# Filling the edge arrays beside the counting, weights on ScalarE's queue, and a coarser sort by source

## The chip, the cores and the metric

The kernel runs on one core of one Trainium2 chip. The metric is the device time of one execution in microseconds (us); the median of three runs is compared. The engines are TensorE (PE, with its weight loads as PEld), VectorE (DVE), ScalarE (ACT), GpSimd (POOL) and SyncE (SP), which issues most DMAs.

## The reference

Four graph layers run on 3125 nodes of 160 features and 53125 edges with a source `src` and a destination `dst`. Layer 0 sums messages by source, the others by destination:

```python
# layer 0
xs, xv = s[dst], v[dst]
tp = concatenate([w0 * xs, w3 * dots, ...])
agg = segment_sum(tp, src, num_segments=N) / 32
# layers 1 and 3
xs, xv = f_s[edge_src], f_v[edge_src]
agg = segment_sum(edge_feat, edge_dst, num_segments=n)
```

Layer 2 is an attention whose maximum and sums go by `dst` too. Within a segment the order of the edges changes nothing but the order of a float32 sum. `src` is in random order; the edges come sorted by `dst`.

## The kernel before

The edges are padded to 53248: 416 chunks of 128, or `TURNS` = 52 turns of eight chunks (`OCT`). The nodes are 25 tiles of 128. A key (k = 0 is the source, k = 1 the destination) splits into its tile `hi` and its place in the tile `lo`. Before the layers run, the kernel sorts the edges twice into DRAM arrays: `sorted_s` (69 floats a row, by source) and `sorted_d` (32 floats a row, by destination). Each tile gets whole slots of 512 rows, so that an edge layer can work slot by slot: it gathers node rows, forms messages and adds them into their tile with a one-hot matmul made from `lo` (column 0 of the row; a filler row holds a value that matches no lane). Rows of one tile may therefore stand in any order inside it.

The stages that the change touches run one behind the other, each a block that ends in a barrier of all engines:

- **prepare** (L98): SP loads the keys and edge vectors (L125 to L128). VectorE clears the two fill tiles (L158 to L162), makes constants from POOL's three iotas (L145 to L147), squares the vectors (L172, L173), and converts keys (L176 to L188). ScalarE takes a square root (L152). SP writes the fill tiles eight times each over `sorted_s` and `sorted_d` (L134), then four rows of keys (L138, L139), and waits for all of them.
- **weights** (L1911): SP issues 33 loads (L1938 to L1947). VectorE waits for all, scales them in place (L1960 to L1966); a single small product runs on TensorE (L1953).
- **count_nodes** (L205): in each turn, for k = 0 and then 1, VectorE waits until TensorE has used the last one-hots of this k (`used`), and writes `hot_hi` (L198, 8 x 26 columns) and `hot_lo` (L200, 8 x 128 columns). TensorE waits for both (`hot`) and adds eight products into a 26 x 128 table of counts (L253). Each k has one buffer of one-hots. Then the counts are turned into first rows (`start`), slots and the like (L282 to L333).
- **place_edges** (L336): for each octet and k, DMAs broadcast the key and tile rows, VectorE makes one-hots (`hots`: L198, L200, and the turned one-hot `place_hot_t` at L455). TensorE keeps a running table of the next free row (L440, copied out by ScalarE at L422) and looks rows up (L442). VectorE counts equal keys ahead of each edge in its chunk (L471), picks the looked-up row (L479), and adds both to a row number (L489). POOL then scatters 128 payload rows with each of 832 indirect DMAs (L523). SP loads the payload (L396) once the scatters that used its buffer have landed (`placed`).

Layer 0 (`edge_layer` "l0", L595) reads `sorted_s` and gathers from `table0` by the destination that stands in each row.

`signals` (L78) makes a stage's semaphores; at its end they are cleared and a barrier follows. The lists of instructions below print a semaphore by the name under which its number was first made, so that "prep_filled" in the counting loop is `used1`.

Of the kernel before, what the change touches and what calls it, by code (L numbers as in the profile page):

```python
# [13 lines left out]
P = 128  # L14
# [11 lines left out]
G = 4  # L26
# [71 lines left out]
def prepare(nc, d, s):  # L98

    with signals(nc) as signal, ExitStack() as ctx:  # L100
        def sb(name, shape, dt=F32):
# [12 lines left out]
        fill = [sb(f"fill{k}", [P, G * SLOTS // 8, (WS, WD)[k]]) for k in range(2)]  # L114
# [4 lines left out]
               for n in ("iota_done", "keys_in", "consts_in", "filled", "made", "rows_made", "stored", "vec3_in", "squared", "rooted")}  # L119
        block = ctx.enter_context(nc.Block())  # L120

        @block.sync
        def _(sp):
            for k in range(2):
                sp.dma_start(kcol_i[k][:, :], d.key_cols[k]).then_inc(sem["keys_in"], 16)  # L125
                sp.dma_start(krow_i[k][:, :], d.key_rows[k]).then_inc(sem["keys_in"], 16)

            sp.dma_start(vec3[:, :, :], d.vec3).then_inc(sem["vec3_in"], 16)  # L128
            sp.wait_ge(sem["filled"], 5)
            stores = 0  # L130
            for k, table in enumerate((d.sorted_s, d.sorted_d)):
                view = table.rearrange("(a p r) w -> a p (r w)", a=8, p=P)
                for a in range(8):
                    sp.dma_start(view[a], fill[k][:, :, :].rearrange("p r w -> p (r w)")).then_inc(sem["stored"], 16)  # L134
                    stores += 1
            sp.wait_ge(sem["rows_made"], 4)
            for k in range(2):
                sp.dma_start(d.keyrow[k].rearrange("(r x) -> r x", x=512), krow[k][:, :]).then_inc(sem["stored"], 16)  # L138
                sp.dma_start(d.hirow[k].rearrange("(r x) -> r x", x=512), hrow[k][:, :]).then_inc(sem["stored"], 16)  # L139
                stores += 2  # L140
            sp.wait_ge(sem["stored"], 16 * stores)

        @block.gpsimd
        def _(pool):
            pool.iota(diff[:, :], [[1, P]], base=0, channel_multiplier=-1).then_inc(sem["iota_done"], 1)  # L145
            pool.iota(lane[:, :], [[1, P]], base=0, channel_multiplier=0).then_inc(sem["iota_done"], 1)
            pool.iota(part[:, :], [[0, 1]], base=0, channel_multiplier=1).then_inc(sem["iota_done"], 1)  # L147

        @block.scalar
        def _(act):  # L150
            act.wait_ge(sem["squared"], 1)
            act.activation(norm[:, :], norm2[:, :], ACT.Sqrt).then_inc(sem["rooted"], 1)  # L152

        @block.vector
        def _(dve):
            made = Steps(dve, sem["made"])
            for k in range(2):
                dve.memset(fill[k][:, :, :], 1.0).then_inc(sem["filled"], 1)  # L158
            dve.wait_ge(sem["filled"], 2)
            dve.memset(fill[0][:, :, 1], 0.0).then_inc(sem["filled"], 1)  # L160
            dve.memset(fill[1][:, :, 1], 0.0).then_inc(sem["filled"], 1)
            dve.memset(fill[1][:, :, 30], 0.0).then_inc(sem["filled"], 1)  # L162
# [42 lines left out]
def count_nodes(nc, s):  # L205

    with signals(nc) as signal, ExitStack() as ctx:
# [127 lines left out]
def place_edges(nc, d, s):  # L336
# [3 lines left out]
    with signals(nc) as signal, ExitStack() as ctx:  # L340
# [23 lines left out]
        for n in ("tiles_in", "keys_in", "pay_in", "hot", "row_ready", "placed"):  # L364
            for k in range(2):
                for u in range(2):
                    sem[n, k, u] = signal(f"place_{n}{k}{u}")
        passed = signal("place_passed")
# [5 lines left out]
        def _(sp):  # L374
            def tiles(u, t, first):
                at = bass.ds(sp.snap((2 * t + u) * (OCT * P)), OCT * P)
                for k in range(2):
                    if not first:
                        sp.wait_ge(sem["hot", k, u], t * 3)
# [3 lines left out]
            def keys(u, t, first):  # L383
                at = bass.ds(sp.snap((2 * t + u) * (OCT * P)), OCT * P)
                for k in range(2):
# [3 lines left out]
                    sp.dma_start(krow[k][u][:, :], d.keyrow[k][at].partition_broadcast(P)).then_inc(sem["keys_in", k, u], 16)  # L389
# [35 lines left out]
        def _(pe):  # L425
            for k in range(2):
                pe.matmul(count[k], s.ident[0:HI, 0:HI], s.start[k][:, :], start=True, stop=False,
                          skip_group_check=True).then_inc(sem["count_added", k], 1)
            with pe.Fori(0, TURNS // 2) as t:
                for u in range(2):  # L430
                    for c in range(OCT):
                        for k in range(2):
                            turn = 2 * t + u
                            if c == 0:
                                pe.wait_ge(sem["hot", k, u], (t + 1) * 3)
# [4 lines left out]
                            pe.matmul(count[k], hot_hi[k][u][:, c, :], hot_lo[k][u][:, c, :], start=False, stop=False,  # L440
# [6 lines left out]
        def _(dve):  # L447
# [10 lines left out]
            def rank(u, t):  # L458
                turn = 2 * t + u
                for half in range(2):  # L460
                    for k in range(2):
# [6 lines left out]
                        for c in range(4 * half, 4 * half + 4):  # L468
                            key = s.key[k][:, bass.ds(turn * OCT + c, 1)]
# [6 lines left out]
                        for c in range(4 * half, 4 * half + 4):  # L476
                            lo = s.lo[k][:, bass.ds(turn * OCT + c, 1)]
# [25 lines left out]

            hots(0, 0)
# [10 lines left out]
        def _(pool):  # L515
            with pool.Fori(0, TURNS // 2) as t:
# [1394 lines left out]
def weights(nc, ctx, d, s):  # L1911

    w = {n: ctx.enter_context(nc.sbuf_tensor(f"w_{n}", list(shape), F32)) for n, shape in WEIGHTS.items()}
# [17 lines left out]
    with signals(nc) as signal, ExitStack() as inner:  # L1931
        loaded, steps, gated = (signal(f"weights_{n}") for n in ("loaded", "steps", "gated"))
        block = inner.enter_context(nc.Block())
        ones = sum(n in ("gamma_s", "beta_s", "gamma_v", "alpha_dot") for n in WEIGHTS)

        @block.sync
        def _(sp):
            for n in WEIGHTS:  # L1938
                src = d.weights[n]
                cols = WEIGHTS[n][1]  # L1940
                if n == "first_s":
                    sp.dma_start(w[n][:, 0:128], src).then_inc(loaded, 16)
                elif n in ("gamma_s", "beta_s", "gamma_v", "alpha_dot"):
                    sp.dma_start(w[n][:, :], src.partition_broadcast(P)).then_inc(loaded, 16)
                else:
                    sp.dma_start(w[n][:, :], src).then_inc(loaded, 16)
            sp.dma_start(s.attr[:, :], d.attr).then_inc(loaded, 16)  # L1947
# [195 lines left out]
```

## Time and profile before

| What | Value |
|---|---|
| Time, median of 3 runs | 6238.39 us (6224.42 to 6240.1) |
| The profiled execution's own time | 6237.28 us |
| Its span (first to last instruction) | 6235.4 us |
| Busy: PE / DVE / ACT / POOL | 80% / 75% / 46% / 64% of the span |
| Granted TensorE clock, mean | 0.94 |
| DMA | 607.37 MB, mean 97 GB/s |

Busy shares are means over stages with different limits; the stages above take the first 1437 us of the span, and are best read one by one. "Idle before" in a row is the engine's idle time just ahead of that row, with what ended it; "issue" stands for no wait that the profile shows. SPq and DVEq rows are what a sequencer does itself: issuing a DMA, register arithmetic.

### The profile page before, as it was taken

The numbers are of one execution on the slowest core, as the hardware profiler recorded it, in microseconds if no ns is written. First come the engines' busy times: TensorE is split into PE (matmuls) and PEld (weight loads), VectorE is DVE, ScalarE is ACT, GpSimd is POOL, SyncE is SP. The second block draws the span as 40 slices with busy tenths as digits, with TensorE's granted clock in tenths as the row PEclk, the third lists the DMA queues.
The fourth block names the chain that finished last, engine by engine and source line by source line (L and its number), as shares of the span: only waits on it lengthen the run. The fifth ranks groups of instructions, "written<-read, shape, count | busy, mean of one in ns | idle before, by whom it ended". The sixth has DMA issues, their size and how long they took to land. (4 is left out here: it accounts for less than half of the span.)

```text
span 6235.4 us, 118391 instructions
## 1 busy us (share of the span) xinstructions
PE 5007.7 (80%) x27459; PEld 3675.1 (59%) x27459; DVE 4649.8 (75%) x14945; ACT 2859.5 (46%) x9291; POOL 4010.3 (64%) x3603
## 2 busy tenths in 40 slices
PE   2776666656999978888779999999999677788886
PEld 1544444433555565555558888888888555555555
DVE  4966666653888849999657877778777577589995
ACT  0021111115899843333347777777777322233332
POOL 0177777774777627777268888878888133277773
PEclk9999999999999979999879999999999766699998
DMA  5133333333555624444323333333333244244444
GB/s 204 35 92 94 97 95 93 92 83 92 131 132 135 122 71 111 112 113 111 70 74 81 83 83 84 85 81 85 84 83 85 53 121 122 79 110 113 111 112 79
DMA packets 561349, 607.37 MB, mean 97 GB/s; under 512 B 250982, under 2 KB 457606, under 8 KB 558966
## 3 DMA queue, kind: packets, MB, share of 16 engines
q0 software_dynamic: 160448, 249.58, 19.5%
q1 hardware_dynamic: 400822, 356.85, 19.0%
q8 instruction: 35, 0.57, 0.0%
q14 instruction: 44, 0.36, 0.0%
HBM read 416.70 MB, written 197.97 MB: 99 GB/s over the span
## 5 line engine op out<-in xcount | busy, mean ns | idle before, releaser
L647 POOL DMA_INDIRECT l_nodes<-table,l_pay x1536 | 1525.9, 993 | 744.7 <-issue 402.3
L735 PE MATMUL pair<-l_msg,l_hot 128*128 128x384 f32 (+1 forms) x3072 | 1202.7, 537 | 190.3 <-DVE l_msg L805 167.1
L671 ACT ACTIVATE l_scaled<-l_nodes,l_pay 128x160 f32<-128x160 f32 x2560 | 858.1, 415 | 910.3 <-DMA l_nodes<-table,l_pay 698.4
L1360 POOL DMA_INDIRECT att_there<-table2s,att_pay x512 | 820.0, 1602 | 285.6 <-issue 174.4
L735 PEld LDWEIGHTS pair<-l_msg,l_hot 128*128 128x128 f32 x3072 | 576.2, 198 | 619.8 <-issue 432.4
L1360 POOL DMA_INDIRECT att_here<-table2d,att_pay x512 | 560.6, 1095 | 156.1 <-issue 155.8
L442 PE MATMUL pair<-now,place_hot_t 26*128 26x128 f32 x1664 | 658.2, 497 | 0.0
L422 ACT ACTIVATE now<-pair 26x128 f32<-26x128 f32 x832 | 222.2, 267 | 889.7 <-PE pair L440 889.7
L523 POOL DMA_INDIRECT sorted_s<-place_pay,sorted_row x416 | 411.6, 990 | 310.8 <-issue 310.8
L523 POOL DMA_INDIRECT sorted_d<-place_pay,sorted_row x416 | 476.1, 1145 | 126.8 <-issue 126.8
L440 PE MATMUL pair<-place_lo,place_hi 128*26 128x128 bf16 x832 | 234.1, 281 | 330.3 <-DVE place_picked L479 272.2
L442 PEld LDWEIGHTS pair<-now,place_hot_t 26*128 26x128 f32 x1664 | 413.0, 306 | 95.9
L1515 PE MATMUL pair<-w_second_v,att_m_t 128*128 128x32 f32 x3072 | 420.6, 274 | 0.0
L1515 PEld LDWEIGHTS pair<-w_second_v,att_m_t 128*128 128x128 f32 x3072 | 392.0, 195 | 0.0
L440 PEld LDWEIGHTS pair<-place_lo,place_hi 128*26 128x26 bf16 x832 | 81.5, 98 | 522.4 <-issue 521.2
L1817 PE MATMUL pair<-sum_msg,sum_hot 128*128 128x164 f32 x1024 | 270.9, 432 | 134.6 <-DVE sum_msg L1839 134.5
L725 PE MATMUL pair<-w_paths,l_hid 64*128 64x192 f32 (+1 forms) x3072 | 371.8, 361 | 1.2 <-DVE l_hid L811 1.2
L1796 POOL DMA_INDIRECT agg<-sum_acc,sum_out_row x128 | 143.2, 1119 | 356.6 <-DVE sum_acc L1852 351.8
L770 DVE TENSOR_SCALAR l_hot<-lane,l_pay 128x128 f32<-128x128 f32 x1536 | 349.5, 297 | 0.0
L1592 DVE TENSOR_TENSOR att_spread_a<-att_vec_a,att_late 128x384 f32<-128x384 f32 x128 | 71.5, 559 | 364.6 <-ACT att_sig L1390 364.6
L1817 PEld LDWEIGHTS pair<-sum_msg,sum_hot 128*128 128x128 f32 x1024 | 227.3, 279 | 178.0 <-DVE sum_msg L1839 178.0
L725 PEld LDWEIGHTS pair<-w_paths,l_hid 64*128 64x128 f32 x3072 | 250.4, 188 | 77.2 <-issue 47.3
(342 smaller groups left out, 12378.0 us busy)
## 6 DMA issues: line engine op xcount, KB each, us to landing
krow<-keyrow SPq DMA_DIRECT2D x104, 512.0 KB, 5.1
agg<-l_acc SPq DMA_DIRECT2D x256, 192.0 KB
value<-att_value SPq DMA_DIRECT2D x128, 320.0 KB, 2.5
sum_value<-value SPq DMA_DIRECT2D x128, 320.0 KB
agg<-l_acc SPq DMA_DIRECT2D x128, 240.0 KB
l_nodes<-table,l_pay POOLq DMA_INDIRECT x1536
sorted_s<-fill SPq DMA_DIRECT2D x8, 2208.0 KB
l_pay<-sorted_s SPq DMA_DIRECT2D x128, 138.0 KB
```

Source lines behind the costliest of these rows:

```text
L422: act.activation(now[k][(c + 1) % 2][:, :], count[k], ACT.Copy).then_inc(sem["count_copied", k], 1)
L440: pe.matmul(count[k], hot_hi[k][u][:, c, :], hot_lo[k][u][:, c, :], start=False, stop=False, skip_group_check=True).then_inc(sem["count_ad ...
L442: pe.matmul(look[k][c // 4][:, c % 4 * P:(c % 4 + 1) * P], hot_t[k][u][:, c * P:(c + 1) * P], now[k][c % 2][:, :], start=True, stop=True, ...
L523: pool.indirect_dma_start(out=table, out_offset=bass.IndirectOffsetOnAxis(ap=row[k][u][:, c:c + 1], axis=0), in_=pay[k][u][:, c, :], in_of ...
L647: pool.indirect_dma_start(out=nodes[b][:, g, :], out_offset=None, in_=table, in_offset=bass.IndirectOffsetOnAxis(ap=pay[b][:, g, 1:2].bitc ...
L671: act.activation(scaled[j.mod(2)][:, g, i, :], nodes[b][:, g, :], ACT.Copy, scale=y).then_inc(scaled_made, 1)
L725: mm = pe.matmul(w_ps[j.mod(2)][:, g, 0:nw], hid[j.mod(2)][h * CS:(h + 1) * CS, m * P:(m + 1) * P], w2[h * CS:(h + 1) * CS, :], start=True ...
L735: mm = pe.matmul(sum_ps[j.mod(2)], hot[j.mod(2)][:, g, :], msg[j.mod(2)][:, g, :], start=(g == 0), stop=(g == G - 1))
L770: st.did(dve.tensor_scalar(hot[h][:, g, :], lane, pay[b][:, g, 0:1], None, ALU.is_equal))
L1360: pool.indirect_dma_start(out=rows[:, g, :], out_offset=None, in_=table, in_offset=bass.IndirectOffsetOnAxis(ap=pay[j.mod(4)][:, g, at:at ...
L1515: mm = pe.matmul(heads[:, :, 16 + 8 * i:24 + 8 * i], mt[:, P * (i + 1):P * (i + 2)], wt["second_v"], start=True, stop=True, skip_group_che ...
L1817: mm = pe.matmul(sum_ps[b], hot[b][:, g, :], msg[b][:, g, :], start=(g == 0), stop=(g == G - 1))
```

## The change

The fill tiles move to POOL in the first stage and live on until the placement ends. Their 16 stores are issued by SP in `count_nodes`, with nobody waiting there; POOL waits for all 16 (`fill_stored`) just ahead of its first scatter. The weight loads are issued by ScalarE in the first stage, behind the square root, and the stage `weights`, which now only waits and scales, stands behind `count_nodes`. For k = 0 the sort key is the tile alone: the one-hot of `lo` is a constant with a one in column 0, made once for each of the two stages; the row of keys, the compared key and the picked column follow.

```diff
@@ prepare @@
-            sp.wait_ge(sem["filled"], 5)
-            stores = 0
-            for k, table in enumerate((d.sorted_s, d.sorted_d)):
...
-                    sp.dma_start(view[a], fill[k][:, :, :].rearrange("p r w -> p (r w)")).then_inc(sem["stored"], 16)
             sp.wait_ge(sem["rows_made"], 4)
...
+            sp.wait_ge(s.rows_stored, 64)
 
         @block.gpsimd
...
+            for k in range(2):
+                pool.memset(s.fill[k][:, :, :], 1.0).then_inc(sem["filled"], 1)
+            pool.wait_ge(sem["filled"], 2)
+            pool.memset(s.fill[0][:, :, 1], 0.0).then_inc(sem["filled"], 1)
...
         @block.scalar
             act.activation(norm[:, :], norm2[:, :], ACT.Sqrt).then_inc(sem["rooted"], 1)
+            load_weights(act, d, s, w)
 
         @block.vector
-            for k in range(2):
-                dve.memset(fill[k][:, :, :], 1.0).then_inc(sem["filled"], 1)
...
@@ onehots @@
+    if k == 0:
+        return (a,)
     b = dve.tensor_tensor(hot_lo[:, :, :], spread(s.lo[k][:, cols], 2, P), spread(s.lane[:, :], 1, OCT),
                           ALU.is_equal)
@@ count_nodes @@
+        @block.sync
+        def _(sp):
+            for k, table in enumerate((d.sorted_s, d.sorted_d)):
+                view = table.rearrange("(a p r) w -> a p (r w)", a=8, p=P)
+                for a in range(8):
+                    sp.dma_start(view[a], s.fill[k][:, :, :].rearrange("p r w -> p (r w)")).then_inc(s.fill_stored, 16)
...
-            pe.wait_ge(sem["zeroed"], 1)
+            pe.wait_ge(sem["zeroed"], 2)
...
-                    pe.wait_ge(sem[f"hot{k}"], (t + 1) * 2)
+                    pe.wait_ge(sem[f"hot{k}"], (t + 1) * (1, 2)[k])
...
             dve.memset(zero[:, :], 0.0).then_inc(sem["zeroed"], 1)
+            dve.tensor_scalar(hot_lo[0][:, :, :], spread(s.lane[:, :], 1, OCT), 0.0, None, ALU.is_equal
+                              ).then_inc(sem["zeroed"], 1)
@@ place_edges @@
+                    row_of = (d.hirow[0], d.keyrow[1])[k]
+                    sp.dma_start(krow[k][u][:, :], row_of[at].partition_broadcast(P)).then_inc(sem["keys_in", k, u], 16)
...
-                            pe.matmul(count[k], hot_hi[k][u][:, c, :], hot_lo[k][u][:, c, :], start=False, stop=False,
+                            pe.matmul(count[k], hot_hi[k][u][:, c, :], hot_lo[k][u * k][:, c * k, :], start=False, stop=False,
...
-                            key = s.key[k][:, bass.ds(turn * OCT + c, 1)]
+                            key = (s.hi[0], s.key[1])[k][:, bass.ds(turn * OCT + c, 1)]
...
+                            lo = s.lo[k][:, bass.ds(turn * OCT + c, 1)] if k else 0.0
...
+            dve.tensor_scalar(hot_lo[0][0][:, 0, :], s.lane[:, :], 0.0, None, ALU.is_equal).then_inc(sem["lane0"], 1)
             hots(0, 0)
...
         @block.gpsimd
+            pool.wait_ge(s.fill_stored, 16 * 16)
@@ program @@
-        prepare(nc, d, s)
-        wt = weights(nc, ctx, d, s)
-        count_nodes(nc, s)
-        place_edges(nc, d, s)
+        with signals(nc) as signal, ExitStack() as first:
...
+            prepare(nc, d, s, w)
+            count_nodes(nc, d, s)
+            wt = weights(nc, s, w)
+            place_edges(nc, d, s)
```

SP's first instructions before, from the load of the edge vectors on ("waits" names the semaphore that is waited for):

```order
L128 DMA vec<-vec_cols 128x1248
L134 DMA sorted_s<-fill 128x4416 [waits prep_filled]
L134 DMA sorted_s<-fill 128x4416 x7
L134 DMA sorted_d<-fill 128x2048 x8
L138 DMA keyrow<-krow_f 104x512 [waits prep_rows_made]
L139 DMA hirow<-hrow_f 104x512
L138 DMA keyrow<-krow_f 104x512
L139 DMA hirow<-hrow_f 104x512
L100 UNCONDITIONAL_BRANCH [waits prep_stored]
L1936 UNCONDITIONAL_BRANCH [waits barrier_Pool_Activation_PE_DVE_SP_release]
```

and the same place after the change:

```order
L127 DMA vec<-vec_cols 128x1248
L130 DMA keyrow<-krow_f 104x512 [waits prep_rows_made]
L131 DMA hirow<-hrow_f 104x512
L130 DMA keyrow<-krow_f 104x512
L131 DMA hirow<-hrow_f 104x512
L100 UNCONDITIONAL_BRANCH [waits rows_stored]
L234 UNCONDITIONAL_BRANCH [waits barrier_Pool_Activation_PE_DVE_SP_release]
L239 DMA sorted_s<-fill 128x4416 x8
L239 DMA sorted_d<-fill 128x2048 x8
L203 UNCONDITIONAL_BRANCH
L378 UNCONDITIONAL_BRANCH [waits barrier_Pool_Activation_PE_DVE_SP_release]
```

The 16 fill stores have moved from ahead of the rows of keys to behind the first barrier, and the end of their stage (L203) waits for no semaphore of theirs.

VectorE's counting loop before (one turn, both k; the first row waits for `used0`, the fifth for `used1`):

```order
L198 ISA [waits prep_consts_in]
L198 TENSOR_TENSOR hist_hi<-hi,lane_f 128x208
L200 REGISTER_ALU
L200 TENSOR_TENSOR hist_lo<-lo,lane_f 128x1024
L198 REGISTER_ALU [waits prep_filled]
L198 TENSOR_TENSOR hist_hi<-hi,lane_f 128x208
L200 REGISTER_ALU
L200 TENSOR_TENSOR hist_lo<-lo,lane_f 128x1024
L275 REGISTER_ALU
L275 COMPARE_AND_BRANCH
```

and after the change:

```order
L191 ISA [waits prep_consts_in]
L191 TENSOR_TENSOR hist_hi<-hi,lane_f 128x208
L191 REGISTER_ALU [waits prep_filled]
L191 TENSOR_TENSOR hist_hi<-hi,lane_f 128x208
L195 REGISTER_ALU
L195 TENSOR_TENSOR hist_lo<-lo,lane_f 128x1024
L279 REGISTER_ALU
L279 COMPARE_AND_BRANCH
```

One of the two large one-hots is gone; between the small one of k = 0 and the pair of k = 1 nothing is left but the wait for `used1`.

## Rows read from the trace of the kernel before

**Rows 1.** Stretch; busy us of PE, PEld, DVE, ACT, POOL; PEclk, DMA share, GB/s

```profile
0.00:103.69 103.69, 0.52 (x2) 0.39 (x2) 25.39 (x78) 1.83 (x2) 0.79 (x8) 1.00 0.79 306
7.00:8.00 1.00, 0.00 (x0) 0.00 (x0) 0.87 (x4) 0.00 (x0) 0.00 (x0) 1.00 0.24 95
103.95:251.81 147.86, 106.40 (x826) 78.22 (x825) 147.86 (x209) 0.00 (x0) 0.00 (x0) 1.00 0.00 0
288.06:1429.20 1141.14, 763.26 (x2435) 482.42 (x2435) 712.56 (x4022) 216.81 (x812) 887.78 (x832) 1.00 0.34 90
1500.00:2100.00 600.00, 582.00 (x2455) 318.17 (x2456) 539.12 (x1670) 543.95 (x1672) 426.49 (x446) 1.00 0.55 133
```

**Rows 2.** Timeline of the first two stages: start and duration in us

```profile
1.06 0.23 POOL L146 IOTA lane<- 128x128 int32 x1
1.75 3.74 DVE L158 MEMSET fill<- 128x4416 f32 x1 [1.75 <-PEq L2136]
8.11 8.30 SPq L134 DMA_DIRECT2D sorted_s<-fill  x8
8.79 1.46 DVE L172 TENSOR_TENSOR square<-vec 128x1248 f32<-128x1248 f32 x1
...
11.77 0.55 ACT L152 ACTIVATE norm<-norm 128x416 f32<-128x416 f32 x1 [9.73 <-DVE norm L173]
...
15.61 0.42 DVE L184 CAST hrow_f<-hrow_i 104x512 f32<-104x512 int32 x1
...
76.24 0.33 SPq L1946 DMA_DIRECT2D w_skip<-weight_skip  x1
...
91.69 0.43 SPq L1947 DMA_DIRECT2D node_attr<-node_vec  x1
95.59 0.20 DVE L1960 TENSOR_SCALAR w_out_s<-w_out_s 96x96 f32<-96x96 f32 x1 [74.40 <-DMA node_attr<-node_vec]
...
102.47 0.23 DVE L1966 TENSOR_SCALAR w_second_v<-w_second_v,w_depth_v 128x32 f32<-128x32 f32 x1
103.69 0.11 DVE L274 MEMSET zero_hist<- 128x64 uint32 x1 [0.98 <-PEq L87]
```

**Rows 3.** Timeline at the end of the counting loop, and its register instructions (ns)

```profile
250.30 0.37 DVE L198 TENSOR_TENSOR hist_hi<-hi,lane_f 128x208 bf16<-128x208 f32 x1
250.44 1.03 PE L253 MATMUL pair<-hist_lo,hist_hi 128*26 128x128 bf16 x8 [0.39 <-DVE hist_lo L200]
250.59 1.22 DVE L200 TENSOR_TENSOR hist_lo<-lo,lane_f 128x1024 bf16<-128x1024 f32 x1
...
251.86 1.03 PE L253 MATMUL pair<-hist_lo,hist_hi 128*26 128x128 bf16 x8 [0.39 <-DVE hist_lo L200]
252.93 0.28 DVE L285 COPY hist<-pair 26x128 f32<-26x128 f32 x1 [0.80 <-PE pair L253]
...
L198 DVEq ALU_OP  x52: 40/40/40, 104.1 to 250.1; - x52
```

**Rows 4.** POOL's scatters in the placement, grouped: busy us, mean ns, idle before

```profile
L523 POOL DMA_INDIRECT sorted_d<-place_pay,sorted_row x416 | 476.1, 1145 | 126.8 <-issue 126.8
L523 POOL DMA_INDIRECT sorted_s<-place_pay,sorted_row x416 | 411.6, 990 | 310.8 <-issue 310.8
```

**Rows 5.** Timeline of POOL and VectorE in the placement: one octet, and another's scatter

```profile
606.84 0.97 POOL L523 DMA_INDIRECT sorted_s<-place_pay,sorted_row  x1 [0.30 <-issue]
...
607.31 1.22 DVE L200 TENSOR_TENSOR place_lo<-lo,lane_f 128x1024 bf16<-128x1024 f32 x1
...
608.11 1.26 POOL L523 DMA_INDIRECT sorted_d<-place_pay,sorted_row  x1 [0.31 <-issue]
608.45 0.73 DVE L455 TENSOR_SCALAR place_hot_t<-hrow,part_f 26x1024 f32<-26x1024 f32 x1
...
321.85 2.91 POOL L523 DMA_INDIRECT sorted_d<-place_pay,sorted_row  x1 [0.30 <-issue]
```

**Rows 6.** The slowest group of indirect DMAs on POOL, in the attention layer

```profile
L1360 POOL DMA_INDIRECT att_there<-table2s,att_pay x512 | 820.0, 1602 | 285.6 <-issue 174.4 <-DMA att_pay<-sorted_d 109.6 <-DVE att_feat L1552 1.5
```

More of the change, by code:

```diff
@@ L113, in prepare @@
         hrow = [sb(f"hrow_f{k}", [rows, 512]) for k in range(2)]
-        fill = [sb(f"fill{k}", [P, G * SLOTS // 8, (WS, WD)[k]]) for k in range(2)]
         vec3 = sb("vec3", [P, CHUNKS, 3])
@@ L118, in prepare @@
         sem = {n: signal(f"prep_{n}")
-               for n in ("iota_done", "keys_in", "consts_in", "filled", "made", "rows_made", "stored", "vec3_in", "squared", "rooted")}
+               for n in ("iota_done", "keys_in", "consts_in", "filled", "made", "rows_made", "vec3_in", "squared", "rooted")}
         block = ctx.enter_context(nc.Block())
@@ L128, in _ @@
             sp.dma_start(vec3[:, :, :], d.vec3).then_inc(sem["vec3_in"], 16)
-            sp.wait_ge(sem["filled"], 5)
-            stores = 0
-            for k, table in enumerate((d.sorted_s, d.sorted_d)):
-                view = table.rearrange("(a p r) w -> a p (r w)", a=8, p=P)
-                for a in range(8):
-                    sp.dma_start(view[a], fill[k][:, :, :].rearrange("p r w -> p (r w)")).then_inc(sem["stored"], 16)
-                    stores += 1
             sp.wait_ge(sem["rows_made"], 4)
             for k in range(2):
[L138 to L141, printed above, removed]
+                sp.dma_start(d.keyrow[k].rearrange("(r x) -> r x", x=512), krow[k][:, :]).then_inc(s.rows_stored, 16)
+                sp.dma_start(d.hirow[k].rearrange("(r x) -> r x", x=512), hrow[k][:, :]).then_inc(s.rows_stored, 16)
+            sp.wait_ge(s.rows_stored, 64)
         @block.gpsimd
@@ L378, in tiles @@
                     if not first:
-                        sp.wait_ge(sem["hot", k, u], t * 3)
+                        sp.wait_ge(sem["hot", k, u], t * (2, 3)[k])
                         settle(sp, passed)
@@ L434, in _ @@
                             if c == 0:
-                                pe.wait_ge(sem["hot", k, u], (t + 1) * 3)
+                                pe.wait_ge(sem["hot", k, u], (t + 1) * (2, 3)[k])
                             if c % 4 == 0:
@@ L1908, with load_weights, weights @@
 }
-def weights(nc, ctx, d, s):
-    w = {n: ctx.enter_context(nc.sbuf_tensor(f"w_{n}", list(shape), F32)) for n, shape in WEIGHTS.items()}
+def load_weights(act, d, s, w):
+    for n in WEIGHTS:
+        src = d.weights[n]
+        if n == "first_s":
+            act.dma_start(w[n][:, 0:128], src).then_inc(s.weights_in, 16)
+        elif n in ("gamma_s", "beta_s", "gamma_v", "alpha_dot"):
+            act.dma_start(w[n][:, :], src.partition_broadcast(P)).then_inc(s.weights_in, 16)
+        else:
+            act.dma_start(w[n][:, :], src).then_inc(s.weights_in, 16)
+    act.dma_start(s.attr[:, :], d.attr).then_inc(s.weights_in, 16)
+def weights(nc, s, w):
     conv = 1.0 / (8 * 96 ** 0.5)
@@ L1931, in weights @@
     with signals(nc) as signal, ExitStack() as inner:
-        loaded, steps, gated = (signal(f"weights_{n}") for n in ("loaded", "steps", "gated"))
+        loaded = s.weights_in
+        steps, gated = (signal(f"weights_{n}") for n in ("steps", "gated"))
         block = inner.enter_context(nc.Block())
[L1934 to L1947, printed above, removed]
         @block.tensor
@@ L1974, in program @@
         s = memory(nc, ctx)
-        prepare(nc, d, s)
-        wt = weights(nc, ctx, d, s)
-        count_nodes(nc, s)
-        place_edges(nc, d, s)
+        w = {n: ctx.enter_context(nc.sbuf_tensor(f"w_{n}", list(shape), F32)) for n, shape in WEIGHTS.items()}
+        with signals(nc) as signal, ExitStack() as first:
+            s.fill = [first.enter_context(nc.sbuf_tensor(f"fill{k}", [P, G * SLOTS // 8, (WS, WD)[k]], F32))
+                      for k in range(2)]
+            s.fill_stored, s.rows_stored, s.weights_in = (signal(n) for n in ("fill_stored", "rows_stored", "weights_in"))
+            prepare(nc, d, s, w)
+            count_nodes(nc, d, s)
+            wt = weights(nc, s, w)
+            place_edges(nc, d, s)
         node_stage(nc, d, s, wt, -1)
```

14 lines of the change are left out of this document (6 added, 8 removed).

## The prediction

> **What bounds the kernel now.** I read the busy time by stretch first, since the shares of the whole span say nothing about stages that run one behind the other. It shows three different limits. Until the counting starts at 103.69 us no compute engine is busy for more than 25.4 us, but the DMA engines are at a share of 0.79: these two stages are transfers and waits [rows 1]. In the counting loop VectorE is busy for all of its 147.86 us, and nothing is transferred (DMA share 0.00) [rows 1]. In the placement POOL is busy for 887.78 of 1141.14 us, and the rest is 832 gaps of 0.30 us that end in no wait ("issue") [rows 4, 5]: 832 x 0.30 = 250 us, and 887.78 + 250 = 1138. POOL never waits there, so the placement lasts as long as POOL's scatters do. Layer 0, which reads the array by source, has TensorE busy for 582 of 600 us [rows 1].
>
> Then I read the timeline of the first 104 us. The reader should see that the fill stores go out at 8.11 us, that VectorE is done with all it owes the next stage's transfers at 15.61 + 0.42 = 16.0 us, and that SP's first weight load comes only at 76.24 us: 60 us are the fill landing. From 76.24 to 95.59 us 33 loads are issued and awaited, and from there to 103.69 us VectorE scales them and a barrier passes [rows 2].
>
> **The change part by part.** The sum is made against the profiled execution's own 6237.28 us, 1.1 us below the median of the runs.
>
> *First stage, shorter.* The fill stores leave it, and VectorE's two clears. The first clear alone runs from 1.75 to 5.5 us [rows 2], but the squares behind the clears also need the edge vectors, and those loads are still running in the window from 7 to 8 us (DMA share 0.24, falling) [rows 1]. So the squares start at about 7.9 instead of 8.79 us; the bounds are 7.0 and 8.79, and I take the value nearest the end of the loads. The square root starts 11.77 - 0.9 = 10.9 and ends at 11.4 us [rows 2]. Behind it ScalarE now issues 33 loads. SP's pitch for the same loads is (91.69 - 76.24) / 32 = 0.48 us [rows 2], so 33 take 15.9 us and ScalarE reaches the barrier at 27.3 us. No row shows ScalarE issuing a DMA. I bound its pitch by SP's shortest issue there, 0.33 us (22.3 us), and by twice SP's pitch (43 us), and take SP's own, since it is the same list. The others are earlier: SP has its four row stores out at 15.1 + 4 x 0.48 = 17 us, and they land a few us later, as the last weight load does by 95.59 - 92.1 = 3.5 us [rows 2]. With 1.0 us of barrier, from VectorE's last scaling at 102.7 to 103.69 us [rows 2], the counting starts at 28.3 instead of 103.69 us: **-75.4 us**.
>
> *The clears on POOL.* They cover 4416 + 2048 elements. VectorE needs 3.74 us for the first [rows 2], 0.85 ns an element. POOL's nearest row is an iota of 128 in 0.23 us, 1.8 ns an element with its start included [rows 2]. So they take 5.5 to 11.6 us and end by 13 us, below 27.3: nothing. If ScalarE's loads did not cover them they would still cost nothing until they took 14 us longer.
>
> What speaks against this part is a lock between the two engines. The rows show it: a scatter of POOL that takes 0.97 us takes 1.26 when `place_hot_t` of VectorE lies in it, and ends 0.19 us after that instruction does, while the one beside the large one-hot keeps its 0.97 [rows 5]. The Trainium skill ("SBUF — State Buffer", section "Who interferes with whom") has the rule: VectorE in a 2-port mode and GpSimd lock each other out, and whoever issues first keeps the pair for its whole instruction. By that rule VectorE's constants wait for POOL's clears; they are ready at 8 to 13 us instead of 3, and as the squares stand behind them the sum would be up to 5 us smaller (6167 us). The rows show the lock in one direction only.
>
> *Weights, moved behind the counting.* By then all loads have landed. What is left is the scaling and a barrier, 95.59 to 103.69: **+8.1 us** [rows 2].
>
> *The counting loop.* Half of the large one-hots go. One turn takes 147.86 / 52 = 2.84 us now, all of it VectorE: 2 x (0.29 + 1.13) [rows 1, 3]. Taking out one large one-hot would leave 1.7 us. But each k has one buffer, and the order of VectorE's instructions shows that only the small one-hot of k = 0 stands between the large one of k = 1 and the next wait for TensorE to let go of that buffer. So large one-hot, its eight products and the next pair now follow one another. From the rows: TensorE starts 0.05 us after the large one-hot ends (250.59 + 1.22 = 251.81, then 251.86); VectorE resumes 1.07 us after that (252.93); a register instruction of 0.04 us stands behind the wait; the small one-hot takes 0.29 to the next start, the large one 1.22 us [rows 3]. That is 2.67 us a turn, with the k = 0 work of both engines hidden inside. 52 x (2.84 - 2.67) = **-9 us**, not 59. The bounds are TensorE's own pace, 106.4 / 52 = 2.05 us (-41) and, if resuming takes 0.17 us longer than the row says, none. The constant one-hot ahead of the loop is 1024 columns: 0.73 (`place_hot_t`) to 1.22 us (the large one-hot) [rows 3, 5]; I take **+0.7**.
>
> *The fill beside the counting.* SP's 16 stores go out from 28.3 us. They took 76.24 - 8.11 = 68 us with their landing [rows 2] and end at about 97 us; the counting ends near 28.3 + 150 = 178 us. POOL's new wait stands ahead of the first scatter, which was at 288.06, where the placement's stretch begins [rows 1], and will be near 212 us. What is queued behind it on POOL are all 832 scatters, but it is met 115 us early: nothing. If the counting did not cover it, the whole 68 us would come back.
>
> *The placement.* VectorE loses one large one-hot of 1.13 us in each of 52 turns, 59 us. POOL is not waiting for VectorE [rows 4], so none of this shows, except once ahead of the first scatter, where VectorE's chain does decide: **-1.1 us**. TensorE's products, the compared rows and the scatters keep number and shape. The outer semaphores add one more clear and barrier at the end: **+1.0** by the same 1.0 us as above [rows 2].
>
> *Layer 0* gathers rows in another order. TensorE bounds it (97% busy [rows 1]): nothing.
>
> **Sum:** -75.4 + 8.1 - 9 + 0.7 - 1.1 + 1.0 = -75.7 us, 6161.6 us; against the median of the runs 6162.7. **I forecast 6162 us.** With ScalarE's pitch, the lock and the counting at their bounds it lies between 6157 and 6192 us (ScalarE -5 to +16, the lock +5, the counting up to +9; TensorE's pace is rival 1).
>
> **The rivals.**
>
> 1. *TensorE paces the counting.* If VectorE resumed before the last product has ended, the loop would come down to 2.05 us a turn, 32 us more than forecast: 6130 us. For it: the products are pipelined, their ends modelled. Against it: VectorE's copy waits 0.80 us for the last group [rows 3]. Chance 0.12.
>
> 2. *The placement's locks fall elsewhere.* POOL's pitch is 0.97 + 0.30 = 1.27 us, and VectorE's locking instruction now comes 1.13 us earlier, almost one pitch, so the pattern should nearly repeat. In all, the stretches cost 887.78 - 832 x 0.97 = 81 us now, 1.55 an octet [rows 1]. If every octet had the worst kind (2.91 instead of 0.97 us [rows 5]), it would be 1.94 x 52 = 101: 6182 us. If half of them vanished: 6122 us. Chance 0.08.
>
> 3. *VectorE's 59 us do show in the placement*: 6103 us. It needs POOL to wait for rows somewhere, and its gaps are all 0.30 us [rows 5]. Chance 0.04.
>
> 4. *The fill is not hidden*, so that the change doesn't do what it says: VectorE or TensorE run at half speed while the fill leaves SBUF, and the counting grows by the 68 us. That gives 6230 us. Against it: the large one-hot takes 1.22 us in the counting without a transfer and 1.22 in the placement beside a DMA share of 0.34 [rows 1, 3, 5]. Chance 0.05.
>
> 5. *Slower: scatters to neighbouring rows.* Sorted by tile only, the 128 rows of 276 bytes that one scatter writes go to about five adjacent rows in each of 25 tiles, instead of 128 scattered places. If such writes hinder one another until POOL is held up, the 416 scatters by source decide. At the slowest group of indirect DMAs in this trace, 1602 ns a piece [rows 6], they cost 416 x (1.602 - 0.990) = 255 us: 6417 us. It decides from 75.7 / 416 = 0.18 us a scatter on, a mean of 1.17 us. Against it: the scatters by destination already write adjacent rows of 128 bytes; their mean is 1145 ns, but the stretched ones explain it, and their plain ones take the same 0.97 us [rows 4, 5]. Chance 0.05. The Trainium skill ("DMA: Bandwidth & Descriptors", section "Specifications") says that below 512 bytes a transfer becomes a read-modify-write, which adjacent rows could make worse; both kinds of scatter have been below that all along.
>
> **How the numbers follow.** The forecast has 0.66. A measurement of this kernel can tell about 0.3%, 19 us, from no change. Faster by more: the forecast, rivals 1 to 3, and 0.02 of rival 4, 0.92. Within it: 0.03 of rival 4. Slower: rival 5, 0.05. The range goes from 6128, which takes in rival 1, to 6192, which takes in the worst of rival 2 and the forecast's own upper bound; the runs before spread over 16 us themselves.
>
> **What would show it.** Right: the counting's first instruction near 28 us, ScalarE's issues ending last in the first stage; turns of 2.67 us in the counting, VectorE idle for about 1 us in each, released by TensorE; the fill's landing inside the counting; scaling of 7 us with no wait for a load; the first scatter near 212 us, and 1141 us from there to the last. Wrong: turns of 2.1 us or below, POOL waiting for `fill_stored` or for rows, scatters by source above 1.1 us in the mean, or a first stage that ends on POOL.

## The result and the profile after

The changed kernel takes **6161.3 us** in the median (6149.85 to 6179.59), the kernel before 6233.98 us beside it: a ratio of 0.9883, 95% interval 0.9866 to 0.9899. The forecast was 6162 us. The profiled execution is the slowest of the four (6179.59 us, span 6177.5), so its stages are compared one by one. The busy time by stretch of the changed kernel: the first stage, the counting, the placement from the first scatter's start to the last one's, and 600 us of layer 0 (columns as in [rows 1]):

```profile
0.00:30.14 30.14, 0.00 (x0) 0.00 (x0) 18.78 (x27) 1.83 (x2) 6.70 (x13) 1.00 0.61 173
30.14:172.40 142.26, 98.30 (x834) 83.77 (x834) 94.36 (x161) 0.00 (x0) 0.15 (x1) 1.00 0.44 186
214.50:1359.80 1145.30, 763.58 (x2437) 482.61 (x2436) 616.64 (x3972) 216.05 (x812) 892.24 (x831) 1.00 0.34 89
1450.00:2050.00 600.00, 579.84 (x2438) 315.89 (x2437) 536.75 (x1665) 541.43 (x1664) 424.81 (x445) 1.00 0.55 132
```

The counting starts at 30.14 instead of 103.69 us. In its 142 us VectorE is now busy for 94 only, where it was busy all the time. In the placement VectorE has lost 712.56 - 616.64 = 96 us of work [rows 1], more than the 59 us of one-hots (the picks for k = 0, whose column is now a constant, take 271 ns each instead of 331), and the stage has not become shorter.

The timeline of the changed kernel's first stage, against [rows 2]:

```profile
1.31 5.51 POOL L140 MEMSET fill<- 128x4416 f32 x2
1.40 5.51 DVE L157 TENSOR_SCALAR ident<-diff 128x128 f32<-128x128 int32 x1 [0.38 <-POOL part L138]
1.54 5.44 DVE L158 TENSOR_SCALAR before<-diff 128x128 f32<-128x128 int32 x1
...
8.11 1.46 DVE L164 TENSOR_TENSOR square<-vec 128x1248 f32<-128x1248 f32 x1 [0.42 <-DMA vec<-vec_cols]
...
11.09 0.41 ACTq L1928 DMA_DIRECT2D w_skip<-weight_skip  x1
...
16.67 1.33 SPq L131 DMA_DIRECT2D hirow<-hrow_f  x1
17.02 1.52 ACTq L1928 DMA_DIRECT2D w_second_v<-weight_second_v  x1
18.57 0.94 ACTq L1928 DMA_DIRECT2D w_two_out<-weight_two_out  x1
...
28.70 0.45 ACTq L1929 DMA_DIRECT2D node_attr<-node_vec  x1
30.05 1.79 SPq L239 DMA_DIRECT2D sorted_s<-fill  x3
...
30.14 0.11 DVE L276 MEMSET zero_hist<- 128x64 uint32 x1 [9.63 <-PEq L87]
```

ScalarE's issues end last, as forecast: 33 of them from 11.09 to 29.15 us, a pitch of (28.70 - 11.09) / 32 = 0.55 us. The first goes out beside the square root and not behind it, and two take 1.52 and 0.94 us, beside and just behind SP's four row stores. Two of VectorE's constants take 5.5 us, side by side, beside POOL's clears; all constants are done by 7.7 us, and the squares end up waiting for `vec` alone.

The timeline of one counting turn of the changed kernel, and VectorE's small one-hots there, grouped (the columns of the last row: busy us, mean ns, idle before):

```profile
33.75 0.38 DVE L191 TENSOR_TENSOR hist_hi<-hi,lane_f 128x208 bf16<-128x208 f32 x1 [0.92 <-PE pair L255]
34.05 1.22 DVE L195 TENSOR_TENSOR hist_lo<-lo,lane_f 128x1024 bf16<-128x1024 f32 x1
35.18 0.37 DVE L191 TENSOR_TENSOR hist_hi<-hi,lane_f 128x208 bf16<-128x208 f32 x1
...
35.32 1.88 PE L255 MATMUL pair<-hist_lo,hist_hi 128*26 128x128 bf16 x16 [0.84 <-DVE hist_lo L195]
36.48 0.38 DVE L191 TENSOR_TENSOR hist_hi<-hi,lane_f 128x208 bf16<-128x208 f32 x1 [0.92 <-PE pair L255]
...
L191 DVE TENSOR_TENSOR hist_hi<-hi,lane_f 128x208 bf16<-128x208 f32 x104 | 38.6, 372 | 47.1 <-PE pair L255 47.1
```

A turn is 36.48 - 33.75 = 2.73 us (2.67 were forecast), and VectorE is idle for 0.92 us in each, always released by TensorE. The fill's transfers fill the same time. The DMA view of 30 to 110 us in 40 slices (2 us each): some 430 GB/s until 92 us, nothing from 96 us on, long before the placement asks for it:

```profile
GB/s 104 428 433 442 424 433 424 433 433 433 433 424 424 424 442 433 433 433 433 424 424 390 440 418 438 414 434 414 442 418 430 299 20 0 0 0 0 0 0 0
```

POOL's scatters in the changed kernel's placement, grouped as in [rows 4]: no wait but its own issue, and the scatters by source, which now go to neighbouring rows, at 1001 instead of 990 ns.

```profile
L532 POOL DMA_INDIRECT sorted_d<-place_pay,sorted_row x416 | 476.9, 1147 | 126.7 <-issue 126.7
L532 POOL DMA_INDIRECT sorted_s<-place_pay,sorted_row x416 | 416.3, 1001 | 310.6 <-issue 310.6
```

### The profile page after: what moved, and what is told of

Its sections match the earlier page's. It is cut to its first block and busy times, and to the rows that moved or that the text cites. A ratio compares the mean times of both kernels' runs of the same rounds, so it can differ in the third digit from the quotient of the medians.

```text
span 6177.5 us, 117953 instructions
## 1 busy us (share of the span) xinstructions
PE 5001.2 (81%) x27459; PEld 3683.4 (60%) x27459; DVE 4496.0 (73%) x14838; ACT 2854.7 (46%) x9291; POOL 4014.6 (65%) x3608
## 5 line engine op out<-in xcount | busy, mean ns | idle before, releaser
L532 POOL DMA_INDIRECT sorted_s<-place_pay,sorted_row x416 | 416.3, 1001 | 310.6 <-issue 310.6
```

The source lines that it names most:

```text
L532: pool.indirect_dma_start(out=table, out_offset=bass.IndirectOffsetOnAxis(ap=row[k][u][:, c:c + 1], axis=0), in_=pay[k][u][:, c, :], in_of ...
```

## The experiments

Runs of one group below share their runs of the kernel before. "First scatter" and "placement" (first scatter's start to last one's) are read from the profile of each run; they were 288.1 and 1140.2 us before, 214.5 and 1145.3 after.

**e1 to e4: parts of the change undone** (before: 6217.81 us).

e1 is the changed kernel again, without an edit.

> The changed kernel itself once more. If the 10 us that its first profile lost behind the placement are the spread of executions, this profile has other times in layer 0 (first gather of layer 0 to the first gather of the next node stage: 719.0 us before, 724.1 in the first profile after) and the first 214 us agree to 0.5 us; the median ratio is 0.987 to 0.990. If the other order of edges slows layer 0, it is again at 724 us or above.

6150.45 us, ratio 0.9892 (0.9876 to 0.9908); first scatter 214.9, placement 1148.4. From the last scatter to the end it takes 4782 us, against 4818 in the first profile after and 4807 before. Over all profiles of this study that part lies between 4774 and 4818 us whatever was edited ahead of it: differences behind the placement are spread, so parts are judged at the first scatter.

e2 takes the fill stores out of `count_nodes` and puts them back into the first stage, awaited:

```diff
@@ prepare @@
+            sp.wait_ge(sem["filled"], 5)
+            for k, table in enumerate((d.sorted_s, d.sorted_d)):
...
+                    sp.dma_start(view[a], s.fill[k][:, :, :].rearrange("p r w -> p (r w)")).then_inc(s.fill_stored, 16)
...
+            sp.wait_ge(s.fill_stored, 16 * 16)
```

> SP issues the 16 fill stores in the first stage again and waits for them there; POOL's clears, ScalarE's loads and the tile-only key stay. My theory: the fill's 68 us cover the loads, so the counting starts at about 7.4 + 68 + 1 = 76 us instead of 30.1, and everything behind it is the same: +46 us, some 6207 us. Rival (the fill is worth all of its 68 us): counting at about 98 us, +68. Rival (the fill slows the counting beside it): the turns of the counting fall below 2.72 us once the fill is gone from there.

6197.26 us, ratio 0.9957 (0.994 to 0.9974); first scatter 266.5, 51.6 us later. The counting loop, now without a transfer, is no faster: from its first small one-hot to the first copy of the counts it takes 140.5 us (82.94 to 223.48), as in the changed kernel (30.77 to 171.32). The busy time in a stretch of it:

```profile
83.10:224.60 141.50, 98.26 (x834) 83.80 (x834) 93.61 (x159) 0.00 (x0) 0.00 (x0) 1.00 0.00 0
```

So the fill hinders neither VectorE nor TensorE, and hiding it is most of the gain. It is worth 52 us and not its whole 68: ScalarE's loads keep the first stage open until 29 us anyway, and what the fill takes up to there costs nothing. The expected 46 us were short: the fill has landed at 76.6 us, 69 after its first store at 7.4, but the four rows of keys behind it keep the stage open until 81.3. ScalarE's loads, which run beside both there, are issued until 80.3 us.

e3 gives the weights their own stage back, ahead of the counting:

```diff
@@ prepare @@
-            load_weights(act, d, s, w)
@@ weights @@
+        @block.sync
+        def _(sp):
+            load_weights(sp, d, s, w)
@@ program @@
+            wt = weights(nc, d, s, w)
             count_nodes(nc, d, s)
-            wt = weights(nc, s, w)
```

> The 33 loads go back to SP and to a stage of their own between the first stage and the counting; the fill beside the counting and the tile-only key stay. My theory: the first stage then ends on VectorE at 20.5 us, the stage of the weights takes 27.4 us as before, the counting starts at about 49 us instead of 30.1, and the 8 us behind the counting go: +11 us in all, some 6172 us. Rival (the loads were worth all of their 19.4 us of issuing and landing): +19 us.

First scatter 224.7, 9.8 us later; 6150.04 us, ratio 0.9887 (0.9868 to 0.9905): in the whole time 10 us drown.

e4 puts the full sort key back, both large one-hots in counting and placement:

```diff
@@ onehots @@
-    if k == 0:
-        return (a,)
@@ place_edges @@
-                    row_of = (d.hirow[0], d.keyrow[1])[k]
+                    row_of = d.keyrow[k]
...
```

> The sort by source goes by the whole key again; the fill and the weights stay moved. My theory: a turn of the counting takes 2.84 us again instead of 2.72, +6 us up to the first scatter; the placement, which POOL bounds, differs by the stretching of scatters alone (1140 us from first to last scatter, against 1145); in all 0 to +8 us. Rival (VectorE's work counts in full): +59 us in the counting and as much in the placement. Rival (scatters to neighbouring rows are slower): the plain scatters by source are shorter than the 0.97 us of the changed kernel. Rival (edge order slows layer 0): 719 us from the first gather of layer 0 to that of the next node stage, against 724.

First scatter 223.0, 8.1 us later; placement 1144.6; 6148.41 us, ratio 0.9889 (0.9872 to 0.9906). The coarser key gives 8 us ahead of the placement and nothing in it, and layer 0 takes 713.3 us with the full key, 714.2 in e1.

**e5 to e8: what is left on the table** (before: 6218.43 us).

e5 gives the counting one-hots two buffers:

```diff
@@ count_nodes @@
-        hot_hi = [sb(f"hist_hi{k}", [P, OCT, HI], BF16) for k in range(2)]
-        hot_lo = [sb(f"hist_lo{k}", [P, OCT, P], BF16) for k in range(2)]
+        hot_hi = [[sb(f"hist_hi{k}{u}", [P, OCT, HI], BF16) for u in range(2)] for k in range(2)]
+        hot_lo = [[sb(f"hist_lo{k}{u}", [P, OCT, P], BF16) for u in range(1 + k)] for k in range(2)]
...
-            with dve.Fori(0, TURNS) as t:
-                for k in range(2):
-                    dve.wait_ge(sem[f"used{k}"], t)
+            with dve.Fori(0, TURNS // 2) as t:
+                for u in range(2):
+                    for k in range(2):
+                        dve.wait_ge(sem[f"used{k}{u}"], t)
...
```

> The changed kernel with two buffers for the one-hots of the counting, used in turn; nothing else differs. My theory: one buffer made large one-hot, products and the next one-hots follow one another (2.72 us a turn). With two, TensorE's 16 products decide: 2.05 us a turn, the loop 107 instead of 141 us, -34 us, VectorE idle for 0.3 us a turn. Rival (VectorE's own pace decides): 1.71 us a turn, -52 us. Rival (resuming after a wait, or the fill's traffic, is what takes the time): 2.7 us a turn still.

6087.44 us, ratio 0.9777 (0.975 to 0.9803); first scatter 163.1, 51.8 us earlier than in e1. The timeline of its loop:

```profile
33.74 2.85 PE L256 MATMUL pair<-hist_lo,hist_hi 128*26 128x128 bf16 x32 [0.39 <-DVE hist_lo L195]
...
112.22 1.07 PE L256 MATMUL pair<-hist_lo,hist_hi 128*26 128x128 bf16 x16 [0.62 <-DVE hist_lo L195]
112.67 1.21 DVE L195 TENSOR_TENSOR hist_lo<-lo,lane_f 128x1024 bf16<-128x1024 f32 x1
113.80 0.64 DVE L191 TENSOR_TENSOR hist_hi<-hi,lane_f 128x208 bf16<-128x208 f32 x2
...
114.37 1.21 DVE L195 TENSOR_TENSOR hist_lo<-lo,lane_f 128x1024 bf16<-128x1024 f32 x1
```

A turn is 114.37 - 112.67 = 1.70 us, VectorE's own work without a gap. I had expected TensorE's 2.05 us a turn as the next limit. But 16 products take 1.07 us here and 1.88 in the changed kernel: a pace that nearly doubles, as between the two levels of the clock (1.2 and 2.4 GHz), behind a dense run of 32 products at 33.74 us. My 2.05 was the pace at the lower level.

e6 moves the weight loads, on ScalarE's queue, from the first stage into the counting:

```diff
@@ prepare @@
-            load_weights(act, d, s, w)
@@ count_nodes @@
+        @block.scalar
+        def _(act):
+            load_weights(act, d, s, w)
```

> ScalarE issues the 33 loads in the counting stage, where it has nothing to do, instead of the first. My theory: ScalarE's issuing ends the first stage, VectorE is done 8 us before it; without it the counting starts at about 21.5 instead of 30.1 us, -8.6 us, and the scaling behind the counting still waits for no load. Rival (SP's four row stores, with their landing, end the first stage): the counting starts at 25 us or later. Rival (loads and fill hinder one another): the scaling waits.

The counting starts at 21.5 instead of 30.6 us (e1), the first scatter stands at 205.8, 9.1 us earlier; 6144.67 us, ratio 0.9879 (0.9851 to 0.9907).

e7 makes the placement's turned one-hot a `tensor_tensor`:

```diff
-                    dve.tensor_scalar(hot_t[k][u][:, :], hrow[k][u][:, :], s.part[0:HI, 0:1], None, ALU.is_equal
-                                      ).then_inc(sem["hot", k, u], 1)
+                    dve.tensor_tensor(hot_t[k][u][:, :], hrow[k][u][:, :], s.part[0:HI, 0:1].broadcast_to([HI, OCT * P]),
+                                      ALU.is_equal).then_inc(sem["hot", k, u], 1)
```

> The turned one-hot of the placement is made by a tensor_tensor of the tile rows with the broadcast lane number, instead of a tensor_scalar. My theory: only that tensor_scalar of VectorE stretches POOL's scatters. Then no scatter takes over 1.1 us, from the first to the last scatter it is 832 x 1.28 = 1065 us instead of 1145, -80 us, although VectorE's instruction gets longer (0.73 to about 1.2 us). Rival (VectorE's instructions with two tensor inputs hold POOL up as well): scatters beside the turned one-hot are stretched to about 1.6 us or more, no gain. Rival (DMA traffic stretches them): the same scatters are as long as before.

My theory fell: the placement is longer, 1158.5 us; 6172.92 us, ratio 0.9911 (0.9882 to 0.9941). The timeline of an octet in e7 shows why:

```profile
605.34 1.20 DVE L462 TENSOR_TENSOR place_hot_t<-hrow,part_f 26x1024 f32<-26x1024 f32 x1
605.82 2.99 POOL L532 DMA_INDIRECT sorted_s<-place_pay,sorted_row  x1 [0.30 <-issue]
606.48 0.36 DVE L191 TENSOR_TENSOR place_hi<-hi,lane_f 128x208 bf16<-128x208 f32 x1
606.76 1.21 DVE L195 TENSOR_TENSOR place_lo<-lo,lane_f 128x1024 bf16<-128x1024 f32 x1
607.90 1.21 DVE L462 TENSOR_TENSOR place_hot_t<-hrow,part_f 26x1024 f32<-26x1024 f32 x1
```

The scatter that starts inside a `tensor_tensor` is held for 2.99 us, into the fourth of them. The row beside the large one-hot that kept its 0.97 us [rows 5] had started ahead of it.

e8 is e5, e6 and e7 together.

> The three edits of the runs with two buffers, with the loads in the counting and with the tensor_tensor together. They lie in different stages, so by my theory they add up: -34 - 8.6 - 80 = -123 us against the changed kernel, some 6040 us, 0.968 of the kernel before. Rival (the fill, which needs 68 us, is no longer covered, as the counting ends near 21.5 + 120 us): POOL waits ahead of its first scatter.

6098.23 us, ratio 0.9801 (0.9778 to 0.9824); first scatter 154.8, placement 1151.2: the two savings ahead of the placement add up (60 us). The 80 us that e7's edit was to bring are missing, and it takes some back.

**e9 to e12: the revised theory, and the key with two buffers** (before: 6237.69 us).

e9 lets the turned one-hot also sum its output, so that VectorE runs its accumulator form:

```diff
+        tally = four("place_tally", [HI, 1])
...
-                    dve.tensor_scalar(hot_t[k][u][:, :], hrow[k][u][:, :], s.part[0:HI, 0:1], None, ALU.is_equal
-                                      ).then_inc(sem["hot", k, u], 1)
+                    dve.tensor_scalar(hot_t[k][u][:, :], hrow[k][u][:, :], s.part[0:HI, 0:1], None, ALU.is_equal, ALU.add,
+                                      accum_out=tally[k][u][:, :]).then_inc(sem["hot", k, u], 1)
```

> The changed kernel with one edit: the turned one-hot of the placement (tensor_scalar, 26x1024, 0.73 us) also sums its output into a spare column (accumulator form). 
6134.51 us, ratio 0.9835 (0.982 to 0.985); placement 1114.8, 33.6 us shorter than e1 (the seven profiles with the coarser key and the plain form lie between 1143.5 and 1148.4). The timeline of an octet in e9, and its scatters grouped:

```profile
615.34 1.26 DVE L463 TENSOR_SCALAR_CACHE_REDUCE place_hot_t<-hrow,part_f 26x1024 f32<-26x1024 f32 x1
616.28 1.46 POOL L533 DMA_INDIRECT sorted_d<-place_pay,sorted_row  x1 [0.30 <-issue]
...
617.96 1.26 DVE L463 TENSOR_SCALAR_CACHE_REDUCE place_hot_t<-hrow,part_f 26x1024 f32<-26x1024 f32 x1
618.05 0.97 POOL L533 DMA_INDIRECT sorted_d<-place_pay,sorted_row  x1 [0.31 <-issue]
...
L533 POOL DMA_INDIRECT sorted_d<-place_pay,sorted_row x416 | 455.0, 1094 | 126.8 <-issue 126.5 <-DVE place_pay L505 0.3
L533 POOL DMA_INDIRECT sorted_s<-place_pay,sorted_row x416 | 407.5, 980 | 311.4 <-issue 311.1 <-DVE place_pay L505 0.3
```

The instruction became longer (1.26 instead of 0.73 us) and POOL faster: the scatter of 618.05 lies wholly beside it at 0.97 us. Of the 100 scatters that start inside the accumulator form here, 57 keep their 0.97 us; of the 30 that start inside the plain form in the changed kernel, 28 take 2.47 us or more. The groups' sum is 862.5 us against 461.3 + 434.9 = 896.2 in e1, and the 33.7 us between them are the placement's gain.

e10 is e5 and e6 together, without e7's edit; e11 is e10 with e9's.

> The changed kernel with two buffers of counting one-hots (as in e5) and the weight loads issued by ScalarE inside the counting stage (as in e6). If the two savings lie in different stages and add up, the counting starts near 22 to 23 us, its turns take 1.71 us, and the first scatter stands near 154 us against 214.9 of the changed kernel (-61: 52 + 9); the ratio to the kernel before is about 0.977 - 0.0015 = 0.976. Rival: with counting this short the fill's landing (stores from 22 us, 68 us long) and the loads beside it reach past the counting and POOL or the scaling waits for them; then the first scatter stands later than 160 us.

> The kernel of e10 with the accumulator form of e9 for the turned one-hot. If e9's theory holds, the placement is 20 to 35 us shorter than in e10 and the time is near 6050 to 6065 us (ratio about 0.971); if any VectorE instruction holds POOL, it is e10's time or above.

e10: 6104.21 us, ratio 0.9794 (0.9777 to 0.9812), first scatter 153.5 and no wait for fill or weights ahead of it. The ratio misses the 0.976: behind the last scatter this profile has 4804 us, e5's 4784, and that spread hides the 9 us. e11: 6076.16 us, ratio **0.974** (0.9727 to 0.9753), placement 1117.9: 28 us below e10, the fastest kernel here, though above the 6050 to 6065 us that I expected.

e12 is e4 with two buffers (the edits of e4 and e5).

> The changed kernel with the full sort key back (both large one-hots in counting and placement) and two buffers of counting one-hots. Theory: with two buffers VectorE paces the counting at its own pace whatever the key; with the full key that is 2.84 us a turn, 148 us in all, as in the kernel before, so that the first scatter stands near 223 us (e4, full key with one buffer: 223.0) and the time is that of e4 within 0.3%. Then the tile-only key is worth its whole 59 us, but only where there are two buffers. Rival: one buffer was what bound the full key too; then the loop comes down to 90 to 110 us and the first scatter to 165 to 185.

6167.36 us, ratio 0.9887 (0.9872 to 0.9902); first scatter 223.3, as in e4, and VectorE never idle in the loop:

```profile
31.00:179.00 148.00, 106.50 (x826) 78.38 (x826) 147.89 (x209) 0.00 (x0) 0.00 (x0) 1.00 0.42 179
```

Two buffers alone are worth nothing, the coarser key alone 8 us, both together 60 (223.0 to 163.1).

## Why the prediction held, and where it was off

- **First stage.** The step held: -73.6 us instead of -75.4. ScalarE's pitch was 0.55 and not SP's 0.48; that is the 2 us. The lock with POOL's clears, which I had priced at up to 5 us, came (two constants took 5.5 us together, where one takes about 0.2 alone) and cost nothing: I had read 7.9 us for the squares from the end of the loads, and the load of `vec` did release them, at 8.11, when the constants had been done for 0.4 us. The Trainium skill ("SBUF — State Buffer", "Who interferes with whom") says that whoever issues first keeps the pair for its whole instruction; the trace agrees, with POOL first. For a scatter it is otherwise: one that started 0.43 us ahead of `place_hot_t` was held by it all the same (last section).
- **Weights behind the counting.** From VectorE's last copy of the counts to the first scatter it was 288.06 - 252.93 = 35.1 us and is 214.50 - 172.40 = 42.1: +7.0, as 8.1 - 1.1 said. In e3 the other way round costs 9.8.
- **Counting loop.** The mechanism held (one buffer, VectorE released by TensorE), the size was a little off: a turn takes 2.73 us, not 2.67, since VectorE resumes 36.48 - 35.32 = 1.16 us after the products begin, where the one row at the loop's end gave 1.07 + 0.04. From VectorE's first instruction of the stage to its last copy of the counts it was 252.93 - 103.69 = 149.2 us and is 172.40 - 30.14 = 142.3: -7.0 us, where -9 + 0.7 = -8.3 were forecast. e5 and e12 show the cause by taking it away: the one-hot's 59 us are there as soon as a second buffer is. My lower bound, TensorE's pace of 2.05 us, was wrong as a bound: e5 goes to 1.70.
- **Fill.** Hidden, as forecast; rival 4 is out. e2 gives its price in the first stage, 52 us. The 68 us of the prediction were for a fill that outlasts the counting, which no run tried.
- **Placement.** POOL bounds it before and after, and VectorE's lost one-hots did not show; rival 3 is out. That it stays the same was off by a few us: 1143 to 1148 us in the profiles with the coarser key and these one-hots, 1140.2 before, 1144.6 and 1140.2 with the full key. The stretched scatters do fall a little differently, as rival 2 said, at 3 to 8 us of the 20 that it priced. My reading that the large one-hot does not stretch a scatter was wrong (e7), and the row that I took for a sign of `place_hot_t` does not tell: the scatter of 1.26 us [rows 5] had started inside the large one-hot and ends 0.84 us behind it (609.37 against 608.53), as the one shown for e7 ends 0.84 us behind the third `tensor_tensor` (608.81 against 607.97). Rows in which `place_hot_t` alone holds a scatter stand in the last section.
- **Scatters to neighbouring rows** (rival 5) are not slower where nothing holds them: 0.97 us each, as before. Their mean is 998 to 1045 ns in the profiles with the coarser key and these one-hots, as more or fewer of them are held, and stays below the 1.17 us from which the rival would decide. Layer 0 does not care about the order: 712 to 724 us in all profiles, 719 before.

Up to the last scatter the two profiles differ by -73.6 + 5.2 = -68 us, the medians by -72.7 (e1: -67.4); what lies between is within the spread behind the placement, so its fit to the forecast's -75.7 is closer than the steps are: first stage and loop were 3 us too optimistic, the placement 3 to 8. That much of the fit is luck, and the +1.0 us at the end is too small to be seen beside that spread.

## What to carry to other kernels

Before work is cut from a busy engine, ask what the loop does with the time: with one buffer the two engines take turns and most of a saving becomes a wait, so the buffer comes first and the cut second. A transfer that nobody needs soon goes beside a stage whose DMA share is 0.00; what it is worth is the stage's end with it there and not, less than its own length where other loads share the stage. Where POOL's indirect DMAs bound a stage, VectorE's instructions count by their form and by where they meet a scatter, and not by their length.

## What the runs showed of the hardware that was not expected

- **Three forms beside a scatter of POOL.** A plain `tensor_scalar` of 0.73 us and a `tensor_tensor` of 1.2 us from two SBUF operands both hold scatters (to 1.29 us below and to 2.99 us in e7); the accumulator form of 1.26 us does not (0.97 us in e9). The Trainium skill ("SBUF — State Buffer", "Who interferes with whom") names all three: 2-port modes lock the pair, a second SBUF input meets GpSimd's reads, the form that writes its accumulator stays outside. The trace agrees with each. A `tensor_tensor` holds a scatter that starts inside it; the scatter of 606.84 us, which had started ahead of one, keeps its 0.97 us [rows 5].
- **A plain `tensor_scalar` and a scatter hold each other, and who started first does not decide.** Two places in the changed kernel's placement, each with a scatter and the `place_hot_t` that starts during it:

```profile
624.06 0.97 POOL L532 DMA_INDIRECT sorted_s<-place_pay,sorted_row  x1 [0.30 <-issue]
624.57 0.97 DVE L462 TENSOR_SCALAR place_hot_t<-hrow,part_f 26x1024 f32<-26x1024 f32 x1
...
778.21 1.29 POOL L532 DMA_INDIRECT sorted_s<-place_pay,sorted_row  x1 [0.31 <-issue]
778.64 0.73 DVE L462 TENSOR_SCALAR place_hot_t<-hrow,part_f 26x1024 f32<-26x1024 f32 x1
```

  Where the instruction starts 0.51 us into the scatter, the scatter keeps its time and the instruction takes 0.97 us instead of 0.73. Where it starts 0.43 us into it, the scatter is held. In this profile three start 0.33 to 0.46 us into a scatter, and the scatters take 1.19 to 1.32 us; eleven start 0.50 to 0.74 us into one, and all those scatters take 0.97 or 0.98 us. Why the border lies there no run shows.
- **The clock's column needs the products' pace beside it.** The granted clock prints 1.00 in the counting of the changed kernel and of e5, while 16 products take 1.88 us in the one and 1.07 in the other. In e5's placement it prints 0.50 and 1.00 again in layer 0 behind it:

```profile
163.10:1310.70 1147.60, 763.60 (x2437) 482.65 (x2436) 617.47 (x3972) 216.84 (x812) 894.33 (x831) 0.50 0.33 89
1400.00:2000.00 600.00, 585.43 (x2467) 320.28 (x2466) 541.88 (x1682) 547.74 (x1682) 429.07 (x449) 1.00 0.55 134
```

  TensorE's 763.60 us there are those of the changed kernel (763.58), whose column says 1.00. The placement thus ran at the lower level in both, and the 1.00 ahead of a trace's first recorded change did not tell the level. POOL bounds that stage, so it costs nothing there.
